# Second-half kernel stores placed between Toeplitz loads, and a cosine made on ScalarE, in an eight-core fused SSM and attention kernel

## The edit

The second half's stores of j = 0 move from ScalarE's queue to SyncE's, between the second and the third Toeplitz load; ScalarE keeps j = 1. VectorE no longer shifts the angle by pi/2 and wraps it again (three passes over 384 elements a partition). Instead ScalarE takes the absolute value of the reduced angle, and two sines in place of one of double size: sin(r), and sin(pi/2 - |r|) by a scale of -1 and a bias tile that GpSimd sets.

```diff
-        for g in range(NG // 2):
+        for g in range(2):
+            load_toep(g)
+        store_kernels(sp, 1, 0)
+        for g in range(2, NG // 2):
             load_toep(g)
         sp.wait_ge(k_stored[1], 64)
 ...
+        pool.memset(half_pi, HALF_PI).then_inc(half_pi_set, 1)
 ...
         def waves(f):
 
-            act.wait_ge(angle_ready, 2 * f + 2)
-            act.activation(trig[:, f], red[:, f], ACT.Sin).then_inc(trig_ready, 1)
-
+            act.wait_ge(angle_ready, f + 1)
+            act.activation(red[:, f, 0], red[:, f, 1], ACT.Abs).then_inc(abs_ready, 1)
+            act.activation(trig[:, f, 1], red[:, f, 1], ACT.Sin).then_inc(trig_ready, 1)
+            act.wait_ge(abs_ready, f + 1)
+            act.activation(trig[:, f, 0], red[:, f, 0], ACT.Sin, scale=-1.0, bias=half_pi).then_inc(trig_ready, 1)
+
+        act.wait_ge(half_pi_set, 1)
         waves(0)
         store_kernels(act, 0, 1)
         waves(1)
-        for j in range(2):
-            store_kernels(act, 1, j)
+        store_kernels(act, 1, 1)
 ...
             ts(r, r, PI_IN, -PI_IN, ALU.min, ALU.max).then_inc(angle_ready, 1)
-            dve.wait_ge(angle_ready, 2 * f + 1)
-            link(ts(t, r, HALF_PI, -TWO_PI, ALU.is_gt, ALU.mult))
-            link(stt(out=t, in0=t, scalar=HALF_PI, in1=r, op0=ALU.add, op1=ALU.add))
-            ts(t, t, PI_IN, -PI_IN, ALU.min, ALU.max).then_inc(angle_ready, 1)
 ...
-            dve.wait_ge(trig_ready, f + 1)
+            dve.wait_ge(trig_ready, 2 * f + 2)
```

More of the change, by code:

```diff
@@ L170, in phase_front @@
     thr, at = scratch(late, at, 1)
+    half_pi, at = scratch(late, at, 1)
     keep, at = scratch(late, at, P)
@@ L193, in phase_front @@
     lora_in, rows_in, norm_in = sem("lora_in"), sem("rows_in"), sem("norm_in")
+    half_pi_set, abs_ready = sem("half_pi_set"), sem("abs_ready")
     zeros_set, xr_ready, wb_ready, pad_stored = sem("zeros_set"), sem("xr_ready"), sem("wb_ready"), sem("pad_stored")
```

## The computation

```python
dt = jnp.exp(log_dt)
Cc = C[..., 0] + 1j * C[..., 1]
A = -jnp.exp(log_A_real) + 1j * A_imag
dtA = A * dt[:, None]
Ct = Cc * (jnp.exp(dtA) - 1.0) / A
P = dtA[:, :, None] * jnp.arange(length, dtype=jnp.float32)
K = 2.0 * jnp.einsum('hn,hnl->hl', Ct, jnp.exp(P)).real
...
x = x + ssm(x)                    # causal convolution of x with K, masked by length
x = x + lora(x)                   # 512x512 product with a low-rank adapter per sequence
x = x + paged_attention(x)        # QKV projection, cached keys and values, softmax, output product
x = x + conditional_mix(x)        # 32x32 product per sequence
```

## Baseline

| | us |
|---|---|
| median of 3 runs | 407.16 (406.48 to 407.69) |
| profiled execution, its own time | 407.84 |
| span of the profiled core (slowest of 8; 394.8 to 406.0) | 406.0 |
| busy in the span: PE / DVE / ACT / POOL | 358.1 / 198.3 / 185.2 / 146.7 |

### One profiled run, no edit

One profiled execution on the slowest core, in us unless ns is written; L12 is line 12 of the kernel. 1 busy time (PEld: TensorE's weight loads), 2 busy tenths in 40 slices (PEclk: granted clock), 3 DMA queues, 4 the chain that ended last, 5 costly groups with the idle time before them and its releaser, 6 DMA issues.

```text
span 406.0 us, 6066 instructions; the slowest of 8 cores (394.8 to 406.0 us)
## 1 busy us (share of the span) xinstructions
PE 358.1 (88%) x2020; PEld 240.5 (59%) x2020; DVE 198.3 (49%) x584; ACT 185.2 (46%) x543; POOL 146.7 (36%) x263
## 2 busy tenths in 40 slices
PE   0125399999999999999999999999999789999996
PEld 0124264444444444476777777777877577777773
DVE  4952332445455451657676767676767624002001
ACT  3002021276988886445756666556766624000000
POOL 4877000266656535276363544536270000000000
PEclk9999999999999999999999999999999969999999
DMA  7967978999955405042606050413249960000000
GB/s 178 267 106 151 159 214 250 311 304 320 326 182 205 174 2 169 40 121 88 204 6 197 13 171 38 136 74 117 91 134 310 319 275 2 0 0 27 0 0 26
DMA packets 22144, 57.90 MB, mean 143 GB/s; under 512 B 2433, under 2 KB 11458, under 8 KB 19554
## 3 DMA queue, kind: packets, MB, share of 16 engines
q1 hardware_dynamic: 15890, 36.99, 31.4%
q0 software_dynamic: 5600, 19.43, 14.6%
q10 hardware_dynamic: 624, 1.10, 1.0%
HBM read 56.91 MB, written 0.61 MB: 142 GB/s over the span
## 4 chain that ended last, share of the span: by engine, by line
PE 44%; DMA 6%; POOL 2%; issue 1%; POOLq 1%; DVE 0%
PE bank L869 14%; PE bank L855 10%; PE bank L831 9%; DMA wqkv<-in_v_rows,v_idx 6%; PE bank L840 5%; PE bank L857 3%; PE bank L841 1%; POOL keys L730 1%; PE bank L811 1%; PE bank L877 0%; POOL wqkv L712 0%; POOLq L1114 0%; PE bank L819 0%; POOLq L725 0%; DVE x L1052 0%
## 5 line engine op out<-in xcount | busy, mean ns | idle before, releaser
L786 PE MATMUL bank<-wqkv,keys 128*128 128x512 f32 x192 | 86.1, 593 | 0.6 <-ACT keys L376 0.6
L855 PE MATMUL bank<-pt_t,wqkv 128*128 128x128 f32 x512 | 68.9, 278 | 4.1 <-DMA wqkv<-in_v_rows,v_idx 4.1
L948 ACT ACTIVATE sm_t<-sm_t,nm_t 128x544 f32<-128x544 f32 x64 | 47.9, 748 | 48.5 <-DVE nm_t L1030 47.5
L831 PE MATMUL bank<-keys,q 128*128 128x512 f32 x128 | 67.1, 607 | 0.0
L855 PEld LDWEIGHTS bank<-pt_t,wqkv 128*128 128x128 f32 x512 | 63.3, 195 | 5.2 <-issue 4.3
L730 POOL COPY keys<-wqkv 128x256 f32 x112 | 43.2, 438 | 57.3 <-issue 57.3
L956 ACT ACTIVATE pt_t<-bank 128x512 f32<-128x512 f32 x64 | 37.7, 588 | 50.9 <-PE bank L841 48.6
L786 PEld LDWEIGHTS bank<-wqkv,keys 128*128 128x128 f32 x192 | 34.8, 190 | 36.2 <-issue 36.2
L869 PE MATMUL bank<-wqkv,q 128*128 128x512 f32 x128 | 55.6, 595 | 0.0
L840 PEld LDWEIGHTS bank<-ident,sm_t 128*128 128x128 f32 x256 | 31.8, 142 | 36.8 <-issue 24.3
L1025 DVE CUSTOM_DVE_ANT_0 sm_t<-bank,rope,fmax_t 128x512 f32<-128x512 f32 x64 | 47.6, 744 | 6.7 <-PE bank L831 5.0
(11 more groups left out here) (153 smaller groups left out, 456.8 us busy)
## 6 DMA issues: line engine op xcount, KB each, us to landing
wqkv<-in_wqkv SPq DMA_DIRECT2D x11, 1024.0 KB, 8.0
wqkv<-in_k_pages SPq DMA_DIRECT2D x8, 1024.0 KB
wqkv<-in_wo SPq DMA_DIRECT2D x8, 1024.0 KB, 23.4
q<-kpad SPq DMA_DIRECT2D x4, 576.0 KB, 9.8
wqkv<-kpad SPq DMA_DIRECT2D x4, 576.0 KB, 9.0
wqkv<-in_wqkv ACTq DMA_DIRECT2D x1, 1024.0 KB
wqkv<-in_wb_t SPq DMA_DIRECT2D x1, 1024.0 KB, 11.1
keys<-in_xr SPq DMA_DIRECT2D x1, 512.0 KB, 5.9
```

The lines of the kernel that those rows point to most:

```text
L786: last = pe.matmul(pJ[u % len(pJ)].rearrange("p g d -> p (g d)"), m.x2t[:, t, c], weights[:, n % W_RING, c], start=(c == 0), stop=(c == LC ...
L831: pe.matmul(pS[i % 2][:], q_of(b, g), kg[b % K_RING][:, :, g], start=True, stop=True).then_inc(scored, 1)
L855: pe.matmul(out, vg[:, b % 2, c, D * g:D * (g + 1)], pt[:, j, P * c:P * (c + 1)], start=(c == 0), stop=False)
L948: act.activation(sm[:, i % 3], sm[:, i % 3], ACT.Exp, bias=nm[:, i % 3:i % 3 + 1], scale=SCALE, accum_out=den[:, i % 4:i % 4 + 1]).then_in ...
```

## On the chip

Faster: a run takes 0.96% less time than it did.

The changed kernel took 403.12 us against 407.16 us: a ratio of 0.9904, interval 0.9876 to 0.9932, so 4.0 us faster. All ratios, and the medians of the experiments, are of executions in which neither die ran at a lowered clock.

The account below looks back on a forecast made before the run. Attention and projection were taken as TensorE-bound, behind a front waiting for Toeplitz loads. The fifth load's spread at about 42 instead of 47.49 us takes 5.5 us off the end: 401.6 us, range 399.8 to 404.4.

Parts of the forecast that it names:

- The cosine was forecast to bring 0.7 us in each half: Angle path: three VectorE passes go, one Sine becomes Abs and two half-size Sines; about 0.7 us gained in each half.
- the second half's stores to go out near 28 us: Front: with the angle path's gain in each half, these stores go out near 28 us, against 29.32 us before.
- the slower outcome: Front, 0.06: ScalarE's stores land behind all loads, third and fourth start 3 us later, Abs exposes table load; about 409 us.
- The third and fourth load were to fill the stream: Toeplitz stream: later loads follow nearly without a gap, the fifth is spread at about 42 instead of 47.49 us.
- the 34 to 35.5 us that were forecast: When the second half's stores should land: two loads' stream plus some 3 to 4 us.
- What follows was to move with the fifth load: Three more convolutions and the adapters keep their order on TensorE and move with it: 5.5 us off the end.

## Looking back

### Why the time fell as forecast in direction, and by less

The convolution kernel's rows come in two halves. Each half is stored by four small stores, and eight Toeplitz loads read them back, the first four the first half's rows and the last four the second's. Each load is spread over the partitions before TensorE can use it.

**The main cause is the order of small stores and large loads in the transfer queues.** Before, four loads of 576 KB were issued ahead of the second half's stores, and SyncE, which issues the loads, waited 13.3 us until the stores had landed. On the slowest core, core 6, it came free at 40.64 us, just behind the fourth load, which was spread here:

```profile
40.29 1.22 DVE L341 COPY wqkv<-wqkv 64x2048 f32<-64x2048 f32 x1 [5.76 <-DMA wqkv<-kpad]
```

The stream of loads meanwhile stood at 17 GB/s for 5 us. With two loads ahead of the stores SyncE waited 2.9 us for them on core 6, and 0.5 us on core 0, now the slowest, and the kernel took 403.12 us in place of 407.16 us. With everything in the change kept but SyncE's stores put back behind four loads it took 406.54 us, a ratio of 0.9994 (0.9968 to 1.0021), although the stores were issued just as early and on both queues. With the stores alone moved the ratio was 0.994 (0.9908 to 0.9972).

Stores on ScalarE's queue thus landed about when the loads issued before them on SyncE's queue had: on the eight cores SyncE came free from 1.55 us before to 3.0 us after the fourth load was spread. The Trainium skill (DMA: Bandwidth & Descriptors, section on queues, rings and completion order) says that both queues use the same 16 engines, and that a transfer's semaphore write lands only after every earlier write of that engine, across its queues. The 13.3 us before and the 10.0 us with the stores shared but behind four loads fit this, but no run here shows the writes of single engines, so it is not shown that this is the reason.

**The cosine was forecast to bring 0.7 us in each half, and the second half's stores to go out near 28 us: this step failed in the first half.** Averaged over the eight cores, the first half's rows came 0.7 us later than before (18.55 us against 17.84 us) and the second half's 0.2 us earlier (27.93 us against 28.13 us). The forecast left out of its sum that Abs needs no sine table and comes first, so that the table's load of 1.28 us, which before ran while VectorE still worked on the angle, falls between Abs and the first Sine; it stood there only as a condition of the slower outcome. The Trainium skill (ScalarE: Activation LUTs, section on table sets) lists abs among the functions that are in every set. The trace agrees: no table was loaded for Abs in either half. In the second half the sine's table was there already, and the forecast gain came: from the first half's rows to the second's it took 9.38 us in place of 10.29 us. That made up for the first half's loss and little more, and the stores went out at 28.7 us on average in place of 28.9 us.

Nor is it shown that the forecast 0.7 us would have come off the end. With the load moved ahead to 6.84 us, the rows of the halves were ready on average at 16.78 and 26.65 us, 1.8 and 1.3 us earlier than in the change (0.3 us of it because VectorE's first work came earlier in that run), and the time was 403.44 us, with a ratio of 0.9894 (0.9828 to 0.9961) that is too wide to tell a microsecond. The first Toeplitz load was issued on average at 22.6 us there, against 22.3 us in the change and 22.8 us before: the first half's rows alone do not set it. Left alone, the cosine measured 0.997 (0.9949 to 0.9991), while the change with its stores behind four loads, which has the same cosine, measured 0.9994 (0.9968 to 1.0021). Whether it is worth nothing or some 0.3% stays open.

**The third and fourth load were to fill the stream, so that the fifth would be spread at 42 us: this failed too, and is the mis-sized term.** The stores landed earlier than the 34 to 35.5 us that were forecast: the fifth load was issued at 31.96 us on core 0 and at 33.74 us on core 6. What failed was the stream. With the stores in between, SyncE waits for the second half's rows before the third load. On core 0 that load went out at 30.23 us, when the first two had nearly drained; the transfers stood at 21 GB/s from 30 to 34 us, and the rate was back (251 GB/s) only from 34 us. One hole of 5 us became another of 4 us. The fifth load was spread at 44.89 us there, in place of 47.49 us on the slowest core before: 2.6 us earlier and not 5.5. Averaged over the eight cores it was 1.0 us (43.4 in place of 44.4 us).

Six of the eight cores had such a hole of some 3 to 4 us. Cores 3 and 6, whose first loads went out latest (23.98 and 23.59 us), had not, as the first two loads were still under way when the third was issued. On core 3 the fifth load was spread at 42.64 us. On core 6 it was 44.99 us all the same: its fourth load was spread 5.5 us after its third, with 18 GB/s from 38 to 39 us, for which no cause was sought.

**What follows was to move with the fifth load, and on the slow cores it moved by more.** The latest core's first projection product came 3.5 us earlier (71.9 to 68.4 us). On core 6 the fifth load's spread came 2.5 us earlier (44.99 us) and the projection 4.9 us earlier (66.98 us). The rest lies in TensorE's pace. Its fifth to seventh convolution on that core after the change:

```profile
46.27 1.93 PE L542 MATMUL bank<-wqkv,new_v 128*32 128x128 f32 x32 [0.93 <-DVE wqkv L347]
...
49.90 1.08 PE L542 MATMUL bank<-wqkv,new_v 128*32 128x128 f32 x32 [0.65 <-ACT wqkv L370]
...
52.06 1.08 PE L542 MATMUL bank<-wqkv,new_v 128*32 128x128 f32 x32
```

The fifth to eighth before, on the same core:

```profile
48.76 1.93 PE L537 MATMUL bank<-wqkv,new_v 128*32 128x128 f32 x32 [5.27 <-DVE wqkv L341]
...
52.26 1.94 PE L537 MATMUL bank<-wqkv,new_v 128*32 128x128 f32 x32 [0.52 <-ACT wqkv L361]
...
56.13 1.94 PE L537 MATMUL bank<-wqkv,new_v 128*32 128x128 f32 x32
...
60.03 1.08 PE L537 MATMUL bank<-q,new_v 128*32 128x128 f32 x32
```

The sixth and seventh group of 32 products took 1.08 us in place of 1.94 us, and from the eighth load's spread to the projection it was 13.3 us in place of 16.0 us. This faster pace made up for part of the missing stream; nothing was forecast of it. Ahead of the fifth group TensorE had stood idle 5.27 us before the change and 0.93 us after it; whether that brought the faster pace earlier was not tested. Over all eight cores it is worth less: that last stretch fell by 0.4 us on average.

**The sum.** Forecast were 5.5 us. The medians are 4.0 us apart; the two profiled executions, on which the terms can be read, 4.7 us (407.84 and 403.12 us, spans of 406.0 and 401.3 us). Of these 4.7 us, 2.6 were there when the fifth load was spread, against the 5.5 that the forecast gave to it. The earlier pace of TensorE on the late cores added 0.9 by the projection (3.5 us), and behind the projection the slowest core's span was 1.2 us shorter, for which no cause was sought. The cosine gave little or nothing. So 2.1 of the 4.7 us were in no step of the forecast, and that the time lies within its range is in part luck. The cores that had been early gained nothing (65.3 us before and 65.8 us after at the projection on core 5, for example), but the time is that of the latest one.

### What to carry to other kernels

A small store that a later load must wait for should not be issued behind large transfers, not even on another engine's queue: count the transfers ahead of it, not the queue that it is on. Moving it forward opens a new hole if the large transfers behind it are then issued too late (here 30.23 us, with the rate back only from 34 us), so follow the transfer rate in windows on both sides of the store. When a function that needs a table is preceded by one that does not, look where the table's load falls: the earlier one can put it on the path.

### What the runs showed of the hardware that was not expected

- With the plain Sine first, its table's load ran ahead of the wait for the angle when that wait alone stood before the function (at 6.84 us; the Sine itself started with the angle at 9.47 us), and behind it when two waits stood there in a row (at 10.23 us, right after the angle).
- The granted clock does not tell TensorE's pace in every record: core 6 shows 1.00 (2.4 GHz) for 43 to 56 us before the change, where 32 products took 1.94 us, and core 0 after it 0.50 (1.2 GHz) for 46 to 53 us, where they took as long. On core 0 the record then reads 0.99 (2.4 GHz) for 53 to 68 us, with 1.08 us for a group, behind a stretch in which TensorE was busy 6.24 of 7 us.
